# Cross-attention and a block-quantised FFN on eight cores: the attention's split bf16 products become fp32 products in row and column tiles

## Chip, cores and metric

One Trainium2 chip, all 8 cores. Each core works alone on 512 of the 4096 tokens, with no communication. The metric is the device time of the slowest core in microseconds, median over runs.

## What is computed

For each of 4 batches with 1024 tokens of width 256, and a context of 77 keys:

```python
x = x + xattn(layernorm(x), ctx, Wq, bq, Wk, bk, Wv, bv, Wo, bo)   # 16 heads of 16
x = x + ffn(layernorm(x))
# xattn: Q, K, V projections; softmax(Q K^T / 4) V for each head; output projection
# ffn:   y = q(gelu(q(x) q(w_fc)^T + b_fc)) q(w_proj)^T + b_proj, hidden width 1024
# q(v):  blocks of 32 along the contraction share an exponent, 3 mantissa bits
```

Matmuls of the attention have to be as exact as fp32.

## The kernel before

A core holds 4 token tiles of 128 (two halves of 256), and one context. Every engine has one hand-written order of work, and waits on counting semaphores; nothing is scheduled by a program.

The order on TensorE is: zero products while the first transfers are under way (`warm`, `WARM` = 9, L377); keys (L384, fp32, 77 columns); transposes of the normalised x (L392); query projections by half and by group of 8 heads (L403, fp32, 256 columns); then the attention; the output projections by tile (L504, fp32) with a bias row product (L502); and the FFN (L533 to L596). The FFN's bias products (L548, L592) have a contraction over 3 partitions: the bias is held as three bf16 rows.

The attention before avoids fp32 products by splitting operands into a bf16 high part and a bf16 rest. `k_hi`, `k_lo`, `q_hi`, `q_lo` come from ScalarE, VectorE and a product that subtracts the high part in place (L411). GpSimd and VectorE spread the keys over heads into `kb_hi` and `kb_lo`, with zeros outside a head's 16 rows. The steps are:

- **Row maxima.** `max_scores` (L431) forms bf16 scores with tokens on partitions, 4 heads at a time: 16 units of 256 + 52 columns. VectorE reduces each (L956, `neg_max`); `max_transpose` (L437) turns them to heads x tokens (`maxT`).
- **Scores.** `scores` (L455 to L458) forms, with keys on partitions, 128 rows x 256 tokens: three bf16 products (hi.hi, lo.hi, hi.lo) and one that adds the negated maxima, with a contraction over the 16 heads (L458, `sel`). There are 20 such units; two make a fill of 512 columns that ScalarE exponentiates (L767, `prob`).
- **Values.** `pv` (L481 to L483) has the probabilities stationary and the values moving, in three bf16 products; p_hi is the upper half of the fp32 words, and VectorE forms `p_lo` = p - p_hi (L951, ten times 512 columns). Two extra value columns are ones, and give the sums of the softmax.
- **Normalising.** VectorE takes reciprocals of 16 sums a token (L962) and multiplies (L967); fp32 transposes (L494) and a copy by ScalarE (L772) give `attnT`.

Between these stand, on VectorE and GpSimd, the quantising of the FFN weights (L920, L1030, L924; L313, L316), whose results are transposed by L517, and from L974 on the second layernorm of each tile.

SyncE issues the loads in the order x (tiles 0, 1), ctx, wk, x (2, 3), wq, w_fc, select, wv, w_fc, wo; ScalarE issues bias, row_bias, const32 and const16.

Of the kernel before, what the change touches and what calls it, by code (L numbers as in the profile page):

```python
# [25 lines left out]
ALU = mybir.AluOpType  # L26
# [8 lines left out]
P = 128  # L35
# [14 lines left out]
UNITS = G * (1 + GH // 2)  # L50
VW = 2 * DH + 2
BLK = 32
# [3 lines left out]
WARM = 9  # L56
BF_AT, BO_AT, BP_AT, BV_AT = 0, HID, HID + D, HID + 2 * D
BIAS_ROWS = (HID + 3 * D) // P
MAX_ORDER = [(i, 2 * g + k) for g in range(G) for i in range(2) for k in range(2)]
# [9 lines left out]
assert 0 < REST <= SLOT and GH * SLOT == P and HB * SUB == P  # L69

CTX_COLS = KEYS + P
ID32, RMASK = 0, P
C32 = P + GH + 2
ID16, HMASK, FOLD = 0, P, P + GH
FOLD_AT = P - P // MC
NEG_ID = FOLD + 2 * P - P // MC
C16 = NEG_ID + P


def xattn_ffn(nc, x, ctx, wk, wq, wv, wo, bias, row_bias, w_fc, w_proj, const32, const16, select, out):  # L80
    es = ExitStack()
    with es:
# [7 lines left out]
        c32 = sb("c32", [P, C32])  # L90
        c16 = sb("c16", [P, C16], BF16)
        sel = sb("sel", [H, H * SLOTS], BF16)
        ident, row_mask, parity = c32[:, 0:P], c32[:, RMASK:RMASK + GH], c32[:, RMASK + GH:]
        ident_bf, head_mask, neg_ident = c16[:, 0:P], c16[:, HMASK:HMASK + GH], c16[:, NEG_ID:]
        x_in = sb("x_in", [P, NT, D])
        ctxT = sb("ctxT", [P, KC, CTX_COLS])
        wkT, wqT, wvT, woT = (sb(n, [P, KC, D]) for n in ("wkT", "wqT", "wvT", "woT"))
        b_in = sb("b_in", [P, 2, G])
# [3 lines left out]
        b_rows = sb("b_rows", [3, BIAS_ROWS * P], BF16)  # L102
        ones = sb("ones", [3, P], BF16)
# [3 lines left out]
        k_hi = sb("k_hi", [P, G, KEYS], BF16)  # L107
        k_lo = sb("k_lo", [P, G, KEYS], BF16)
        kb_hi = sb("kb_hi", [P, G, GH * SLOTS], BF16)
        kb_lo = sb("kb_lo", [P, G, GH * SLOTS], BF16)  # L110
        v_main = sb("v_main", [P, PAIRS, VW])
        v_rest = sb("v_rest", [P, G, GH // 2, VW])
        vm_part = [sb(f"vm_part{n}", [P, PAIRS, VW], BF16) for n in range(2)]
        vr_part = [sb(f"vr_part{n}", [P, G, GH // 2, VW], BF16) for n in range(2)]

# [14 lines left out]
        q_hi = sb("q_hi", [P, G, TOK], BF16)  # L130
        q_lo = sb("q_lo", [P, G, TOK], BF16)
        neg_max = sb("neg_max", [P, NT, H], BF16)
        maxT = sb("maxT", [H, TOK], BF16)
# [73 lines left out]
        def max_bank(u, s):  # L207

            return MX0 + s % 2 if u else SC0 + s % 4
# [160 lines left out]
        def _(pe):  # L370
# [16 lines left out]
            def x_transpose(t):  # L387
                if t == 0:
                    pe.wait_ge(ld["c32"], 16)
# [880 lines left out]
```

## Time and profile before

| | |
|---|---|
| median of 3 runs | 74.55 us (73.64 to 75.91) |
| profiled execution, slowest core (core 1) | span 73.5 us |
| TensorE busy | 61.6 us (84%), 472 instructions |
| VectorE busy | 52.9 us (72%) |
| ScalarE busy | 36.3 us (49%) |
| GpSimd busy | 39.4 us (54%) |
| chain that ended last | PE 69%, DMA 11%, issue 6%, DVE 6%, ACT 3% |

PE is TensorE, PEld its weight loads, DVE VectorE, ACT ScalarE, POOL GpSimd, SP SyncE. A matmul's own duration includes its way through the array; matmuls overlap, so that the distance from one start to the next is what one costs. An fp32 product is two matmul instructions in the trace: L403 has 16 instructions for 8 products.

### The profile page before, as it was taken

To read this page: it belongs to the slowest core of one execution; us is meant where nothing else is said; L and a number is where in the kernel's file an instruction comes from. 1 tells how busy PE (TensorE), PEld (TensorE's weight loads), DVE (VectorE), ACT (ScalarE), POOL (GpSimd) and SP (SyncE) were. 2 spreads that over 40 slices of the span, in tenths; PEclk is the share of its full clock that TensorE was granted. 3 is DMA by queue.
4 is the path that set the end of the run, shared out by engine and by line. 5 is a ranking of instruction groups with operands and counts; after the bars stand their busy time and mean duration, and the time that the engine had idled before them with its cause. 6 is when DMAs were issued, how large, how long until landed. Compare 5 with 4: busy or idle time off the path is not lost.

```text
span 73.5 us, 1678 instructions; the slowest of 8 cores (70.1 to 73.5 us)
## 1 busy us (share of the span) xinstructions
PE 61.6 (84%) x472; PEld 38.1 (52%) x472; DVE 52.9 (72%) x127; ACT 36.3 (49%) x75; POOL 39.4 (54%) x57
## 2 busy tenths in 40 slices
PE   0990069799999996999999999999999989997950
PEld 0320066677476752565466567786725313675730
DVE  2000536877979199999938999888779999999130
ACT  4200005125622776126432566787996859886900
POOL 5100222979505599997294995389873264673000
PEclk9999855555899999999999999999999999999999
DMA  0368998930078000000000000000000000002222
GB/s 0 86 127 255 275 213 195 385 142 1 5 210 366 9 0 0 0 0 9 0 9 0 0 0 0 0 0 9 0 0 4 0 0 0 0 9 71 71 71 71
DMA packets 2600, 4.76 MB, mean 65 GB/s; under 512 B 514, under 2 KB 1424, under 8 KB 2464
## 3 DMA queue, kind: packets, MB, share of 16 engines
q1 hardware_dynamic: 2132, 4.46, 20.4%
q10 hardware_dynamic: 460, 0.21, 1.1%
q8 instruction: 4, 0.07, 0.3%
q14 instruction: 4, 0.03, 0.2%
HBM read 4.13 MB, written 0.52 MB: 63 GB/s over the span
## 4 chain that ended last, share of the span: by engine, by line
PE 69%; DMA 11%; issue 6%; DVE 6%; ACT 3%; SPq 1%; DVEq 0%; ACTq 0%
DMA wkT<-wk 11%; PE ps L403 8%; PE ps L504 6%; PE ps L458 5%; PE ps L596 4%; PE ps L431 4%; PE ps L550 4%; PE ps L455 3%; PE ps L584 3%; PE ps L481 3%; PE ps L384 3%; PE ps L456 2%; PE ps L457 2%; PE ps L548 2%; PE ps L517 2%
## 5 line engine op out<-in xcount | busy, mean ns | idle before, releaser
L767 ACT ACTIVATE prob<-ps 128x512 f32<-128x512 f32 x10 | 6.0, 597 | 8.9 <-PE ps L458 8.8
L951 DVE TENSOR_TENSOR p_lo<-prob 128x512 bf16<-128x512 f32 x10 | 10.1, 1026 | 0.0
L956 DVE TENSOR_REDUCE neg_max<-ps 128x4 bf16<-128x308 f32 x16 | 6.8, 468 | 2.5 <-PE ps L431 2.5
L258 POOL TENSOR_TENSOR rstd<-mv,neg_half 128x1 f32<-128x1 f32 (+1 forms) x6 | 3.6, 608 | 9.0 <-DVE mv L941 6.7
L219 POOL TENSOR_TENSOR hq<-hid,h_mag 128x768 bf16<-128x768 f32 (+1 forms) x4 | 5.5, 1372 | 5.4 <-DVE h_mag L924 5.4
L403 PE MATMUL ps<-xnT,wqT 128*128 128x256 f32 x16 | 6.0, 525 | 0.6 <-ACT xnT L745 0.6
L313 POOL TENSOR_TENSOR wf_nat<-wf_nat,w_mag 128x512 f32<-128x512 f32 x4 | 4.6, 1156 | 3.3 <-DVE w_mag L924 3.3
L313 POOL TENSOR_TENSOR wp_nat<-wp_nat,w_mag 128x512 f32<-128x512 f32 x4 | 4.6, 1158 | 2.8 <-DVE w_mag L924 2.8
L458 PE MATMUL ps<-maxT,sel 16*128 16x256 bf16 x20 | 5.6, 278 | 0.0
L384 PE MATMUL ps<-ctxT,wkT 128*128 128x77 f32 x8 | 2.0, 423 | 4.3 <-DMA wkT<-wk 4.3
L788 ACT ACTIVATE hid<-ps 128x512 f32<-128x512 f32 x8 | 4.8, 601 | 1.5 <-PE ps L550 1.4
L455 PE MATMUL ps<-q_hi,kb_hi 128*128 128x256 bf16 x20 | 5.5, 276 | 0.0
L931 DVE BATCH_NORM_STATS2 stats<-x_in 128x6 f32<-128x256 f32 x4 | 1.5, 418 | 5.5 <-DMA x_in<-x 5.5
L457 PE MATMUL ps<-q_hi,kb_lo 128*128 128x256 bf16 x20 | 5.5, 272 | 0.0
L456 PE MATMUL ps<-q_lo,kb_hi 128*128 128x256 bf16 x20 | 5.4, 272 | 0.0
L377 PE MATMUL ps<-idle 128*128 128x512 bf16 x9 | 3.7, 592 | 1.9 <-DVE idle L1087 1.9
L920 DVE TENSOR_REDUCE h_mag<-hid 128x16 f32<-128x512 f32 x8 | 5.2, 675 | 0.0
L751 ACT ACTIVATE k_hi<-ps,b_in 128x77 bf16<-128x77 f32 x2 | 0.7, 326 | 9.3 <-PE ps L384 9.3
L431 PE MATMUL ps<-kb_hi,q_hi 128*128 128x256 bf16 (+1 forms) x32 | 4.4, 246 | 0.9 <-DVE neg_max L956 0.7
L810 ACT ACTIVATE hqT<-ps 128x512 bf16<-128x512 bf16 x8 | 4.7, 596 | 0.9 <-PE ps L584 0.9
L316 POOL TENSOR_TENSOR wf_q<-wf_nat,w_mag 128x512 bf16<-128x512 f32 x4 | 4.7, 1182 | 0.6
L316 POOL TENSOR_TENSOR wp_q<-wp_nat,w_mag 128x512 bf16<-128x512 f32 x4 | 4.7, 1180 | 0.6
(129 smaller groups left out, 172.0 us busy)
## 6 DMA issues: line engine op xcount, KB each, us to landing
wf_nat<-w_fc SPq DMA_DIRECT2D x2, 512.0 KB, 9.7
wp_nat<-w_proj SPq DMA_DIRECT2D x1, 1024.0 KB, 5.1
x_in<-x SPq DMA_DIRECT2D x2, 256.0 KB, 7.5
out<-y SPq DMA_DIRECT2D x4, 128.0 KB, 1.8
wkT<-wk SPq DMA_DIRECT2D x1, 256.0 KB, 7.8
wqT<-wq SPq DMA_DIRECT2D x1, 256.0 KB, 9.2
wvT<-wv SPq DMA_DIRECT2D x1, 256.0 KB, 8.3
woT<-wo SPq DMA_DIRECT2D x1, 256.0 KB, 8.8
```

The costliest lines, as they stand in the source:

```text
L219: return engine.tensor_tensor(hq[:, t, cols].rearrange("p (b k) -> p b k", k=BLK), hid[:, t, cols].rearrange("p (b k) -> p b k", k=BLK), h ...
L313: g.tensor_tensor(w, w, m, ALU.add).then_inc(s_wadd, 1)
L316: g.tensor_tensor(dst, w, m, ALU.subtract).then_inc(s_wq, 1)
L403: i = mm(ps[:, Q0 + n, 0:HALF], wqT[:, k, n * P:(n + 1) * P], xnT[:, k, half(u)], start=(k == 0), stop=(k == KC - 1))
L431: last = mm(dst[:, :, keys], q_hi[:, c // 2, tok(2 * u + i)], k[:, 4 * (c % 2):4 * (c % 2) + 4, :], start=True, stop=True)
L455: mm(dst, kb_hi[:, g, cols], q_hi[:, g, half(u)], start=True, stop=False)
L456: mm(dst, kb_hi[:, g, cols], q_lo[:, g, half(u)], start=False, stop=False)
L457: mm(dst, kb_lo[:, g, cols], q_hi[:, g, half(u)], start=False, stop=False)
L458: i = mm(dst, sel[:, at:at + P], maxT[:, half(u)], start=False, stop=True)
L767: a(prob[:, u, 2 * f:2 * f + 2, :].rearrange("p a n -> p (a n)"), ps[:, SC0 + (5 * u + f) % 2, :], ACT.Exp, scale=DH ** -0.5).then_inc(s_e ...
L951: v.tensor_tensor(p_lo[:, u, units, :], prob[:, u, units, :], p_hi[:, u, units, :], ALU.subtract).then_inc(s_plo, 1)
L956: v.tensor_reduce(neg_max[:, 2 * u + i, 4 * c:4 * c + 4], ps[:, max_bank(u, s), 0:4 * KEYS].rearrange("p (h k) -> p h k", h=4), AX.X, ALU. ...
```

## The change

Everything from the projections to `attnT` is computed another way; the FFN's steps stay, except for the bias rows.

- **Keys and queries** stay fp32 (`kb`, `kr`, `q`); the splits, their products (L411) and the steps on three engines that made them are gone. Each group of 32 partitions (two heads, a "pair") is used as a row tile: stationary and moving operand are 32 partitions high. `kb` holds each key twice, masked for the one or the other head of the pair.
- **Row maxima**: for a tile of 128 tokens, 2 groups x 4 row tiles of 154 columns, each row tile into its own bank, at first for whole tiles (`max_scores`), then in parts of two row tiles (`max_scores_part`).
- **Scores**: the first 64 keys in `scores_main`, row tiles again, 4 banks at once; the remaining 13 keys of all 8 heads of a group in `scores_rest`, full height. The negated maxima are added by bf16 selector products.
- **Sums and values**: the probabilities move now, and the values are stationary. `attend_main` writes 32 output partitions for each of 4 fills (column tiles); `attend_rest` is full width. The sums come from products with selectors `sum_rest`, `sum_main` that place 4 ways of 128 tokens in one block of 128 x 128. There is one reciprocal of 128 x 128 per half, spread back by 4 products (`spread`), and `normalise` writes `attnT` directly. `p_lo`, the transposes L494 and the copies L772 are gone.
- **Selectors and constants**: GpSimd builds the fp32 identity, the selectors and repeated contexts from a constant of 48 KB, ahead of its first square root. The large constants (195 KB) and `select` (40 KB) are no longer loaded, and ctx shrinks from 205 to 80 KB.
- **Loads**: x in three pieces (tile 0, tile 1, tiles 2 and 3); the last follows wk and wq. ctx is issued by ScalarE.
- **Bias rows** are padded with zeros from 3 to 128 partitions, so their products have full height.
- **Zero products**: `WARM` is 20, and `fill` puts 4 or 6 products of 240 zero columns at eight places on TensorE.

```diff
-WARM = 9
+WARM = 20
+IDLE = 240
...
+            for t in range(2):
+                sp.dma_start(x_in[:, t, :], x[:, t, :]).then_inc(ld[f"x{t}"], 16)
+            for name, dst, src in (("wk", wkT[:, :, :], wk), ("wq", wqT[:, :, :], wq), ("x23", x_in[:, 2:4, :], x[:, 2:4, :]),
+                                   ("wf0", wf_nat[:, 0:HID], w_fc[:, 0:HID]), ("wv", wvT[:, :, :], wv),
...
+            def fill(n, bank, start=True):
+
+                for _ in range(n):
+                    mm(ps[:, bank, 512 - IDLE:], idle[:, 0:P], idle[:, 0:IDLE], start=start, stop=True, skip_group_check=True)
...
+            def max_products(t, parts, bank):
+
+                for g in range(G):
+                    for j in parts:
+                        rows = slice(j * BLK, (j + 1) * BLK)
+                        i = mm(ps[:, bank + j - parts[0], g * 2 * KEYS:(g + 1) * 2 * KEYS], q[rows, g, tok(t)],
+                               kb[rows, g, :, :].rearrange("p k i -> p (k i)"), start=True, stop=True)
+                i.then_inc(s_ms, 1)
...
+            def scores_main(u):
...
+                for g in range(G):
+                    cols = slice(g * HALF, (g + 1) * HALF)
+                    for n, (keys, against) in enumerate(((kb[:, g, 0:MAIN, :], q[:, g, half(u)]), (sel_main[:, g, :, :], maxT[:, half(u)]))):
+                        for j in range(GP):
+                            rows = slice(j * BLK, (j + 1) * BLK)
+                            i = mm(ps[:, FILL_BANK[MAIN_FILLS[u][j]], cols], keys.rearrange("p k i -> p (k i)")[rows, :], against[rows, :], start=(n == 0), stop=(n == 1))
...
+            def attend_main(u):
+
+                pe.wait_ge(s_exp, exps_to(MAIN_FILLS[u][-1]))
+                for v in range(WAYS):
+                    for j, x in enumerate(MAIN_FILLS[u]):
+                        i = mm(ps[j * BLK:(j + 1) * BLK, PV0 + 1, 0:P], sum_main[:, v, :, :, :].rearrange("p r w i -> p (r w i)"), way(u, x, v),
+                               start=False, stop=(v == WAYS - 1), skip_group_check=True)
+                i.then_inc(s_sum, 1)
+                for g in range(G):
+                    for j, x in enumerate(MAIN_FILLS[u]):
+                        i = mm(ps[j * BLK:(j + 1) * BLK, PV0, g * HALF:(g + 1) * HALF], v_main[:, GP * g + j, :], prob[:, x, g, :],
+                               start=False, stop=True, skip_group_check=True)
+                i.then_inc(s_pv, 1)
...
-            def p_low(u, f):
-                dve.wait_ge(s_exp, 5 * u + f + 1)
-                units = slice(2 * f, 2 * f + 2)
-                v.tensor_tensor(p_lo[:, u, units, :], prob[:, u, units, :], p_hi[:, u, units, :], ALU.subtract).then_inc(s_plo, 1)
...
+            def reciprocal_sums(u):
+                dve.wait_ge(s_sum, u + 1)
+                v.reciprocal(rsum[:, u, :], ps[:, PV0 + 1, 0:P]).then_inc(s_rcp, 1)
```

The order of work moves at three places. On TensorE, from the row maxima of the first half to the scores of the first half, before (units of one key block each; L458 is the selector product):

```order
L431 MATMUL ps<-kb_hi,q_hi 128x4x64
L431 MATMUL ps<-kb_hi,q_hi 128x4x13
L455 MATMUL ps<-q_hi,kb_hi 128x256
L456 MATMUL ps<-q_lo,kb_hi 128x256
L457 MATMUL ps<-q_hi,kb_lo 128x256
L458 MATMUL ps<-maxT,sel 128x256
```

and the same place now:

```order
L439 MATMUL ps<-kb,q 128x154 x8
L431 MATMUL ps<-xnT,wqT 128x256 x4
L405 MATMUL ps<-idle 128x240 x4
L439 MATMUL ps<-kb,q 128x154 x8
L660 MATMUL ps<-b_rows,ones 128x256
L662 MATMUL ps<-wvT,ctx_main 128x256 x2
L439 MATMUL ps<-kb,q 128x154 x4
L466 MATMUL ps<-consts,neg_max 128x128 x2
L481 MATMUL ps<-q,kb 128x256 x4
L481 MATMUL ps<-maxT,sel_main 128x256 x4
```

All maxima of a half's first two tiles now stand ahead of its scores in two large pieces, and the scores of four fills come in one piece. On TensorE, from the last scores of the second half to the first output projections, now:

```order
L481 MATMUL ps<-q,kb 128x256 x4
L481 MATMUL ps<-maxT,sel_main 128x256 x4
L481 MATMUL ps<-q,kb 128x256 x4
L481 MATMUL ps<-maxT,sel_main 128x256 x4
L523 MATMUL ps<-prob,sum_main 32x128 x16
L528 MATMUL ps<-prob,v_main 32x256 x8
L405 MATMUL ps<-idle 128x240 x6
L537 MATMUL ps<-rsum,spread 128x128 x4
L550 MATMUL ps<-b_rows,ones 128x256
L552 MATMUL ps<-woT,attnT 128x256 x2
```

where before `pv` and `scores` alternated by fill (L481 to L483 here are the three bf16 value products):

```order
L437 MATMUL ps<-c,neg_max 16x128 x2
L455 MATMUL ps<-q_hi,kb_hi 128x256
L456 MATMUL ps<-q_lo,kb_hi 128x256
L457 MATMUL ps<-q_hi,kb_lo 128x256
L458 MATMUL ps<-maxT,sel 128x256
L481 MATMUL ps<-vm_part,prob 128x34
L482 MATMUL ps<-vm_part,prob 128x34
L483 MATMUL ps<-vm_part,p_lo 128x34
```

The values and sums of a half now come after all its scores, and a reciprocal on VectorE stands between them and the projections. On VectorE, from the first layernorm of tiles 0 and 1 on, now:

```order
L929 BN_STATS stats<-x_in 128x6 x2
L934 BN_AGGR mv<-stats 128x2 x2
L939 TENSOR_SCALAR mv<-mv 128x2
L929 BN_STATS stats<-x_in 128x6 x2
L915 TENSOR_SCALAR xn<-x_in,mv,rstd 128x256 x2
L934 BN_AGGR mv<-stats 128x2 x2
L939 TENSOR_SCALAR mv<-mv 128x2
L1063 SCALAR_TENSOR_TENSOR kb<-ps,consts 128x154 x2
L915 TENSOR_SCALAR xn<-x_in,mv,rstd 128x256 x2
L950 TENSOR_REDUCE neg_max<-ps 128x4x4
L918 TENSOR_REDUCE w_mag<-wf_nat 128x32
L950 TENSOR_REDUCE neg_max<-ps 128x4x4
```

The statistics of tiles 2 and 3 (the second L929) moved ahead of the centring of tiles 0 and 1 (the first L915), which before stood directly behind its own square root.

## Rows read from the trace of the kernel before

**Rows 1.** Cores: span from first to last instruction, mean granted clock.

```profile
core 1: 73.5 us, clock 0.930
core 6: 70.1 us, clock 0.951
```

**Rows 2.** Windows, core 1: length, busy us of each engine (instructions), PEclk, DMA.

```profile
9.89:17.08 7.19, 6.56 (x21) 5.24 (x22) 5.17 (x14) 1.89 (x5) 4.44 (x9) 0.50 0.74 218
17.08:25.53 8.45, 8.28 (x53) 5.78 (x51) 5.91 (x12) 4.20 (x11) 4.41 (x6) 0.90 0.35 126
25.53:52.60 27.07, 26.05 (x272) 16.84 (x270) 24.48 (x54) 15.33 (x28) 20.67 (x23) 1.00 0.01 2
52.60:73.50 20.90, 16.92 (x125) 9.04 (x122) 15.37 (x42) 13.58 (x32) 7.90 (x10) 1.00 0.08 26
```

**Rows 3.** Chain of waits, core 1: start, us, what.

```profile
1.95 7.81 DMA wkT<-wk
...
13.33 3.75 PE ps L403 x8
...
22.50 0.58 PE ps L611 x4
...
51.55 1.06 PE ps L504 x4
```

**Rows 4.** TensorE timeline, core 1: first score product, and one unit.

```profile
25.53 0.27 PE L455 MATMUL ps<-q_hi,kb_hi 128*128 128x256 bf16 x1
...
29.41 0.27 PE L455 MATMUL ps<-q_hi,kb_hi 128*128 128x256 bf16 x1
29.52 0.27 PE L456 MATMUL ps<-q_lo,kb_hi 128*128 128x256 bf16 x1
29.63 0.27 PE L457 MATMUL ps<-q_hi,kb_lo 128*128 128x256 bf16 x1
29.83 0.28 PE L458 MATMUL ps<-maxT,sel 16*128 16x256 bf16 x1
30.04 0.31 PE L431 MATMUL ps<-kb_hi,q_hi 128*128 128x256 bf16 x2
```

**Rows 5.** One group of TensorE instructions: busy us, mean ns, idle before.

```profile
L548 PE MATMUL ps<-b_rows,ones 3*128 3x512 bf16 x8 | 3.0, 380 | 0.4 <-ACT xqT L776 0.2
```

**Rows 6.** TensorE timeline of core 6, up to the first query projection.

```profile
1.88 4.00 PE L377 MATMUL ps<-idle 128*128 128x512 bf16 x9 [1.88 <-DVE idle L1087]
7.27 1.09 PE L384 MATMUL ps<-ctxT,wkT 128*128 128x77 f32 x8 [1.40 <-DMA wkT<-wk]
...
9.86 3.75 PE L403 MATMUL ps<-xnT,wqT 128*128 128x256 f32 x8 [1.07 <-DMA wqT<-wq]
```

**Rows 7.** DMA issues: KB each, us from issue to landing.

```profile
wqT<-wq SPq DMA_DIRECT2D x1, 256.0 KB, 9.2
```

**Rows 8.** SyncE timeline, core 1: issue of wq.

```profile
2.89 1.04 SPq L239 DMA_DIRECT2D wqT<-wq  x1
```

**Rows 9.** Groups of VectorE instructions, by form.

```profile
L951 DVE TENSOR_TENSOR p_lo<-prob 128x512 bf16<-128x512 f32 x10 | 10.1, 1026 | 0.0
...
L920 DVE TENSOR_REDUCE h_mag<-hid 128x16 f32<-128x512 f32 x8 | 5.2, 675 | 0.0
L920 DVE TENSOR_REDUCE w_mag<-wf_nat 128x32 f32<-128x1024 f32 x2 | 2.4, 1212 | 0.0
...
L967 DVE TENSOR_TENSOR attn<-ps,rsum 128x256 f32<-128x256 f32 x4 | 1.7, 415 | 0.0
...
L962 DVE RECIPROCAL rsum<-ps 128x16 f32<-128x16 f32 x4 | 1.0, 257 | 1.6 <-PE ps L483 1.5
```

**Rows 10.** GpSimd timeline, core 1: root, copy, memset.

```profile
1.59 0.33 POOL L263 MEMSET v_main<- 128x272 f32 x1
...
8.75 0.72 POOL L258 TENSOR_TENSOR rstd<-mv,neg_half 128x2 f32<-128x2 f32 x1 [6.67 <-DVE mv L941]
10.29 0.20 POOL L305 COPY v_main<-c 128x16 f32<-128x16 f32 x1 [0.82 <-DMA c<-const]
```

More of the change, by code:

```diff
@@ new lines, in scores_rest @@
+            def scores_rest(u):
+                if u:
+                    pe.wait_ge(s_mTc, 2)
+                    pe.wait_ge(s_mx, 6)
+                else:
+                    pe.wait_ge(s_sel, 2)
+                    pe.wait_ge(s_kr, G)
+                    pe.wait_ge(s_vr, 1)
+                for g in range(G):
+                    dst = ps[:, FILL_BANK[REST_FILL[u]], g * HALF:(g + 1) * HALF]
+                    mm(dst, kr[:, g, :, :].rearrange("p h s -> p (h s)"), q[:, g, half(u)], start=True, stop=False)
+                    i = mm(dst, sel_rest[:, g * GH:(g + 1) * GH, :].rearrange("p h s -> p (h s)"), maxT[:, half(u)], start=False, stop=True)
+                i.then_inc(s_sc, 1)
@@ new lines, in way, with attend_rest @@
+            def way(u, x, v):
+                return prob[:, x, v % G, (v // G) * P:(v // G + 1) * P]
+            def attend_rest(u):
+                x = REST_FILL[u]
+                pe.wait_ge(s_exp, exps_to(x))
+                if u:
+                    pe.wait_ge(s_attn, 2)
+                else:
+                    pe.wait_ge(s_sums, 3 * WAYS)
+                    pe.wait_ge(s_vm, 2)
+                for v in range(WAYS):
+                    mm(ps[:, PV0 + 1, 0:P], sum_rest[:, v, :, :, :, :].rearrange("p j r w i -> p (j r w i)"), way(u, x, v), start=(v == 0), stop=False, skip_group_check=True)
+                for g in range(G):
+                    mm(ps[:, PV0, g * HALF:(g + 1) * HALF], v_rest[:, g, :, :].rearrange("p h d -> p (h d)"), prob[:, x, g, :], start=(g == 0), stop=False, skip_group_check=True)
@@ L497, in wo_project, with spread_reciprocals @@
+            def spread_reciprocals(u):
+                pe.wait_ge(s_rcp, u + 1)
+                for v in range(WAYS):
+                    at = (v % G) * HALF + (v // G) * P
+                    i = mm(ps[:, PV0 + 1, at:at + P], spread[:, v, :, :, :].rearrange("p j i d -> p (j i d)"), rsum[:, u, :], start=True, stop=True)
+                i.then_inc(s_bc, 1)
             def wo_project(t):
@@ L636, in _ @@
             q_project(1, 0)
[L637 to L638 removed]
             q_project(1, 1)
+            fill(4, 6)
+            max_scores(1)
             values_inputs()
             values_main()
+            max_scores_part(2, 0)
             max_transpose(0)
+            scores_main(0)
             values_rest()
[L644 to L648 removed]
@@ L668, in _ @@
[L668 to L683 removed]
+            max_scores_part(2, 1)
+            scores_rest(0)
+            max_scores_part(3, 0)
@@ L684, in _ @@
+            pe.wait_ge(s_vm, 2)
+            fill(4, 6)
+            max_scores_part(3, 1)
+            attend_rest(0)
+            max_transpose(1)
+            fill(4, 1)
+            scores_rest(1)
+            scores_main(1)
+            attend_main(0)
+            fill(6, 0)
+            spread_reciprocals(0)
             wo_project(0)
-            for f in range(1, 4):
-                pv(2, f)
+            wo_project(1)
+            attend_rest(1)
+            attend_main(1)
             weight_transpose(0, 0)
-            pv(2, 4)
```

645 lines of the change are left out of this document (261 added, 384 removed).

## Prediction

> **What bounds the kernel now.** I read the cores first: they span from 70.1 to 73.5 us, and the slowest one is measured [rows 1]. Then the windows: TensorE is the engine that has no room. From the first score product (25.53) to the end of the last output projection (52.6) it is busy 26.05 of 27.07 us; VectorE stands behind it with 24.48, ScalarE with 15.33 [rows 2]. The chain of waits says the same: it runs through the transfer of wk (7.81 us), then nearly all on TensorE [rows 3]. Two things stand out. From 9.89 to 17.08 the granted clock is 0.50: products run at 1.2 GHz, and the eight instructions of the first two query projections take 3.75 us (0.47 each), where the four of an output projection at full clock take 1.06 (0.265 each) [rows 2, 3]. And a unit of scores takes 0.63 us, from 29.41 to 30.04, of which its three bf16 products start 0.11 apart, while the selector product, only 16 rows high, starts 0.20 after the one before and holds the next one off for 0.21 [rows 4]: about 0.1 us is lost on the way into and out of a lower tile.
>
> Prices at full clock, per product: fp32 with 256 columns 2 x 0.265 = 0.53; fp32 with 128 columns 2 x 0.145 = 0.29 (four instructions in 0.58) [rows 3]; bf16 with 256 columns 0.11 [rows 4]. I sum against the profiled execution's 73.5 us, in four stages. The median of the runs is 74.55, so 1.05 is added at the end.
>
> **Stage A, up to the second query projection (ends 17.08 before).** The transfers ahead of the third x piece shrink. Before, wq was the fifth on SyncE, issued at 2.89 and landed 9.2 later, at 12.1 [rows 7, 8]; up to it 1229 KB lay in that queue and 204 KB in ScalarE's. Now x23 is fifth with 1024 KB, and 135 KB are in the other. The first window's transfers go at 218 GB/s [rows 2], so 274 KB less are 1.1 us: x23 lands at about 11.0. It gates the centring of tiles 0 and 1, since its statistics stand ahead of it on VectorE. From there: statistics 0.75, centring 0.73, last transpose, copy by ScalarE and hand-offs about 1.1 together: the projections start at 13.6, against 13.33. GpSimd is the other gate: after its constant has landed it makes 14 copies ahead of its first root, which at 0.20 to 0.33 each [rows 10] take about 3.3 us; on a core whose transfers are as late as core 1's that ends near 10.5, so the root is at 11.2 and costs nothing. Whether the clock holds is the point. Core 6 ran its key products at full clock (1.09 us, at 7.27) behind 9 zero products, and had fallen to 0.47 an instruction at 9.86 after idling 1.4 and 1.07 us [rows 6]. Twenty zero products last some 2.5 us longer than nine, up to the keys, and eight fills bridge the next gap. I take the clock as held: 8 x 0.265 = 2.1, so A ends at 15.7. **-1.4** (if not held, 17.35: +0.3).
>
> **Stage B, to the first score product (8.45 us before)** [rows 2]. The reductions become larger: two rows give 1.05 ns an element beyond a fixed part (675 ns for 512, 1212 for 1024) [rows 9], so 1232 elements take 1.43. Chain: copy of q 0.6; maxima products 0.55 to 1.2 (below); reduction 1.4; the weights' block maximum 1.2, which covers the next products; reduction 1.4; transposes, copy, hand-offs 1.0. That is 6.45: **-2.0**.
>
> **Row and column tiles.** No row shows unlike tiles side by side. Four products of a group read different partitions and write different banks or partitions; the bounds are one after the other (0.53 each) and four at once (0.53 together). The lone half-width rows are no help: both L611 instructions of a product use one tile, at 0.145 each [rows 3]. I take the end with four at once: nothing they read or write is shared, and the full-width rows show that neither reading an operand nor writing PSUM holds a stream back beyond its 0.265. Whoever takes the other end gets the last rival. The Trainium skill (TensorEngine Tiling, Theoretical Speedup) says up to 4 times for a small dimension of 32; no run here shows it yet.
>
> **Stage C, scores to last output projection (27.07 before).** TensorE work, four at once:
> - scores_main, twice: 2 groups x (0.53 + 0.11) = 1.28, so 2.56; scores_rest, twice 1.28, 2.56
> - three maxima parts, two tiles abreast: 4 x 0.145 = 0.58 each, 1.74
> - values_rest 0.11 + 1.06 = 1.17
> - attend_rest, twice: 4 x 0.29 + 2 x 0.53 = 2.22, so 4.44; attend_main, twice: 4 x 0.29 + 2 x 0.53, so 4.44
> - spread, twice 4 x 0.29, so 2.32; output projections 4 x 1.17 = 4.68; transposes of weights and maxima 1.2
> - changes of tile shape: some 10 outside waits, at 0.1 [rows 4], 1.0
>
> Sum 26.1. What waits are added: VectorE's chain of reduction, block maximum, reduction (0.78 + 1.2 + 0.78) holds the fourth maxima part about 0.8; maxT 0.6; the product of factors (0.42, L967) stands between spread and projection, 0.6 and 0.2; fills beyond the waits they lie in 0.4. Sum 28.7: **+1.6**. The ten p_lo steps (10.1 us of VectorE, 1.03 each) [rows 9] go without shortening this sum, since TensorE is the bound; they make room for the block maxima. The reciprocal of 128 columns is unpriced. Its rows give 257 ns for 16 columns and, for a product over 256, 415 [rows 9]: between 0.3 us and 8 x 0.257 = 2.06. I take 1.2, the middle. It lies behind the value products and fills of 1.06 + 0.6 (second half: 1.06 + a weight transpose 0.5), and costs nothing; at 2.06 it costs about 0.5 a half. (VectorE: DVE Perf Modes in the Trainium skill has the divide repeat 8 times; an estimate from that is 128 x 8 / 0.96 = 1.07 us.)
>
> **Stage D, the FFN and the end (20.90 before).** The eight bias products L548 (380 ns each for 512 columns) [rows 5] and four of 256 columns are 3 rows high; full height saves the change of shape, by the price of the selector product 0.1 on one side at least [rows 4], 1.2 in all. TensorE is busy 16.9 of the 20.9 us [rows 2], so not all of it shows: I take **-0.8** (bounds 0 and 1.2). VectorE's work after the last projection is unchanged.
>
> Sum: 73.5 - 1.4 - 2.0 + 1.6 - 0.8 = 70.9, and with 1.05 it is **72.0 us**, faster by 3.4%.
>
> **Rivals.**
> - *Passes block the tiles (slower).* An fp32 product is two instructions on one tile. If they start strictly in order, the second pass waits for the first, and the next tile's first pass stands behind it: each product then costs one instruction's time instead of a quarter of two. Per half, scores_main goes from 1.28 to 2 x (4 x 0.265 + 0.11) = 2.34, sums from 1.16 to 16 x 0.145 = 2.32, values from 1.06 to 8 x 0.265 = 2.12: +3.3 a half, 6.6; with 0.6 in stage B 72.0 + 7.2 = 79.2. It decides once the second-pass wait is over a third of this. For it: the two instructions per product in the rows, and starts in order everywhere in the timeline. Against: an instruction that streams 256 fp32 columns twice needs 512 / 2.4 = 213 ns at the granted clock and costs 265 [rows 3], so the stream leaves gaps, and nothing shows that another tile's stream has to wait for it. The Trainium skill (TensorE: Matmul & The Clock Gate, Part 3) says that matmuls keep their program order at start and end; whether tiles side by side suffer from that with two passes no row shows. Chance 0.17.
> - *Weight loads set the pace in row tiles (slower).* A load of 128 fp32 columns bounds the 77-column keys at about 0.12 an instruction (L384 on core 6, 1.09 for eight) [rows 6]. If loads of the four tiles follow each other, scores_main costs 16 x 0.12 + 0.2 = 2.1 a half and maxima 16 x 0.12 = 1.9 a tile, not 0.6: 1.6 + 0.4 x 3 + 1.4 = about +4.2, 76. Chance 0.09.
> - *The clock is not held.* Then stage A gains nothing (+1.7 against the sum) and maxima and transposes up to about 18.5 run at half: 74.0, no change. For it: core 6's fall after short idling. Chance 0.11.
> - *No tiles side by side at all.* Scores +2 x 3.8, sums +2 x 3.5, values +2 x 3.2, maxima +7: 72 + 28 = 100. Chance 0.03.
>
> **Chances and range.** The forecast itself has 0.60, with its own range of 69 to 74 from the gate of x23 (1 us either way), the waits in C (1 us) and the reciprocal (1.0); 0.56 of it lies under 73.06. A measurement of this kernel can tell about 2% from no change. With a third of the clock rival and small parts of others: faster 0.60, same 0.14, slower 0.26. The range goes from 68.5 to 79.5, and leaves out the worst of the second-pass rival, the last, and a small part below.
>
> **What would show it.** A: first query projections at 0.265 an instruction, starting near 13.6 on a late core; PEclk at 1.0 through 18 us. Tiles: in scores_main, eight instructions with starts a few tens of ns apart in fours (right), 0.265 apart (second rival case), 0.12 apart (loads). C: from first score to last projection 28 to 29 us. Reciprocal near 1.2 and TensorE not idle before L537. The prediction is wrong if scores to projections take over 31 us, or if the root of tiles 0 and 1 on GpSimd is later than the statistics of tiles 2 and 3.

## The result and the profile after

The changed kernel takes 80.17 us (median of 4 runs, 79.79 to 80.63) where the kernel before takes 74.98 beside it: a ratio of 1.082, 95% interval 1.049 to 1.115. It is slower, and lies above the range of the prediction. Some executions of a kernel run slower than its others, mostly with one die at a lower clock: the ratios and the medians of the experiments leave them out, and of the traces of experiments 4 and 10, which are of such executions, only rows that do not hang on it are read.

The cores after, beside [rows 1]: span, and mean granted clock.

```profile
core 6: 73.6 us, clock 1.000
core 7: 78.4 us, clock 0.935
```

The windows of the slowest core, core 7, cut where [rows 2] cut core 1 before (first query projections, up to the first score product, up to the last output projection, the end), with the third stage in three pieces: length, busy us of each engine, PEclk, DMA share, GB/s.

```profile
13.77:17.52 3.75, 3.75 (x9) 2.92 (x10) 0.05 (x1) 0.47 (x1) 1.42 (x5) 0.50 0.48 119
17.52:25.81 8.29, 7.54 (x69) 5.61 (x69) 4.98 (x6) 3.15 (x8) 0.00 (x0) 0.93 0.23 97
25.81:47.38 21.57, 20.00 (x231) 15.10 (x235) 11.25 (x23) 6.30 (x12) 12.70 (x13) 1.00 0.01 3
47.38:52.60 5.22, 2.81 (x40) 2.10 (x32) 1.77 (x5) 4.06 (x6) 4.79 (x7) 1.00 0.00 0
52.60:56.48 3.88, 3.79 (x13) 2.88 (x14) 1.99 (x8) 1.46 (x3) 1.69 (x4) 0.56 0.00 0
56.48:78.40 21.92, 15.33 (x133) 9.78 (x129) 15.43 (x43) 14.10 (x33) 8.40 (x10) 1.00 0.07 25
```

By the prediction's four stages:

| stage | before | forecast | after |
|---|---|---|---|
| A, end of the second query projection | 17.08 | 15.7 | 17.52 |
| B, to the first score product | 8.45 | 6.45 | 8.29 |
| C, to the last output projection | 27.07 | 28.7 | 30.67 |
| D, to the end | 20.90 | 20.1 | 21.92 |
| span | 73.5 | 70.9 | 78.4 |

No stage came out as forecast, and the misses are about alike, 1.8 to 2.0 us each. VectorE has indeed been emptied: in the middle of C it is busy 11.25 of 21.57 us, where it was 24.48 of 27.07 [rows 2]. Yet two stretches stand out: 5.22 us in which TensorE is busy 2.81, and 3.88 us behind them in which it is at work, but at a granted clock of 0.56.

The chain of waits of after, core 7, beside [rows 3]: start, us, what.

```profile
2.88 7.13 DMA x_in<-x
...
48.98 1.28 ACT L801
...
52.13 0.42 DVE attnT L969
...
53.05 1.71 PE ps L552 x4
...
54.97 1.51 PE ps L552 x4
```

The chain leaves TensorE at 48.28, behind the last values, for ScalarE: the copy of the attended values (48.37), then a table load (48.98). Three timelines show why: TensorE, VectorE and ScalarE of core 7, around 50 us (start, us, engine, line, what; in brackets the idle time before and who ended it).

```profile
48.63 1.12 PE L537 MATMUL ps<-rsum,spread 128*128 128x128 f32 x8
...
52.69 0.36 PE L550 MATMUL ps<-b_rows,ones 128*128 128x256 bf16 x1 [2.50 <-DVE attnT L969]
52.84 1.92 PE L552 MATMUL ps<-woT,attnT 128*128 128x256 f32 x4
```

```profile
47.51 0.96 DVE L962 RECIPROCAL rsum<-ps 128x128 f32<-128x128 f32 x1 [1.37 <-PE ps L523]
...
51.80 0.42 DVE L918 TENSOR_REDUCE x_mag<-xc 128x8 f32<-128x256 f32 x1 [3.31 <-ACT xc L809]
52.13 0.74 DVE L969 TENSOR_TENSOR attnT<-attended,ps 128x256 f32<-128x256 f32 x2
```

```profile
48.37 0.60 ACT L789 ACTIVATE attended<-ps 128x512 f32<-128x512 f32 x1 [6.64 <-PE ps L528]
48.98 1.28 ACT L801 ACT_TABLE_LOAD   x1
50.28 1.02 ACT L798 ACTIVATE wfT<-ps 128x1024 bf16<-128x1024 bf16 x1
51.20 0.50 ACT L809 ACTIVATE xc<-x,mv 128x256 f32<-128x256 f32 x1
```

The factors for the last two output projections (L969) need the spread products and the attended copy. In the first half they start 1.17 us after the first spread product (40.76, 41.93), which would be 49.8 here; they start at 52.13. In VectorE's program they stand behind the block maximum of the second normalisation (L918); that wants the centred tile (L809) from ScalarE; and in ScalarE's program the centring stands behind the attended copy, which waits 6.64 us for the last values, a table load and a weight copy. So a row that belongs to the FFN holds the attention's last step, TensorE is idle 2.50 us, and the four products behind it take 1.92 us from 52.84 (recorded), against 1.03 where the clock is whole. All eight cores show the 2.50; on cores 3 and 6 the products behind it keep the whole clock.

The tiles do run side by side. TensorE of core 7 at the first scores, eight instructions (four fp32 products, one in each row tile) and the selector products behind them:

```profile
25.81 0.71 PE L481 MATMUL ps<-q,kb 32*128 32x256 f32 x8 [0.73 <-ACT maxT L781]
26.32 0.32 PE L481 MATMUL ps<-maxT,sel_main 32*128 32x256 bf16 x4
```

Eight instructions have 0.51 us (25.81 to 26.32), 0.064 each; of the output projections, which use the whole array, each has 0.22 (0.87 for four in the chain of the first half).

### The profile page after: what moved, and what is told of

Same layout as the page of the kernel before. It is cut to its first block, busy times and chain, and to the rows that moved or that the text cites. A ratio compares the mean times of both kernels' runs of the same rounds, so it can differ in the third digit from the quotient of the medians.

```text
span 78.4 us, 1707 instructions; the slowest of 8 cores (73.6 to 78.4 us)
## 1 busy us (share of the span) xinstructions
PE 62.6 (80%) x526; PEld 43.0 (55%) x526; DVE 40.5 (52%) x100; ACT 31.9 (41%) x67; POOL 38.0 (48%) x73
## 4 chain that ended last, share of the span: by engine, by line
PE 54%; DVE 12%; DMA 9%; issue 9%; ACT 9%; SPq 2%; DVEq 0%; ACTq 0%
DMA x_in<-x 9%; PE ps L431 7%; PE ps L552 6%; PE ps L439 6%; PE ps L481 3%; PE ps L496 3%; PE ps L523 3%; PE ps L514 3%; PE ps L405 2%; PE ps L528 2%; PE ps L647 2%; PE ps L516 2%; DVE h_mag L918 2%; DVE xq L1014 2%; DVE hq L228 2%
## 5 line engine op out<-in xcount | busy, mean ns | idle before, releaser
L400 PE MATMUL ps<-idle 128*128 128x512 bf16 x20 | 6.0, 470 | 1.9 <-DVE idle L1077 1.9
L950 DVE TENSOR_REDUCE neg_max<-ps 128x16 bf16<-128x1232 f32 x2 | 2.9, 1441 | 6.7 <-PE ps L439 6.7
L552 PE MATMUL ps<-woT,attnT 128*128 128x256 f32 x16 | 5.6, 494 | 0.0
L918 DVE TENSOR_REDUCE h_mag<-hid 128x16 f32<-128x512 f32 x8 | 5.3, 679 | 0.4 <-ACT hid L805 0.2
L439 PE MATMUL ps<-kb,q 32*128 32x154 f32 x64 | 4.8, 315 | 0.5 <-DVE neg_max L956 0.5
L929 DVE BATCH_NORM_STATS2 stats<-x_in 128x6 f32<-128x256 f32 x4 | 1.6, 422 | 6.9 <-DMA x_in<-x 6.9
L405 PE MATMUL ps<-idle 128*128 128x240 bf16 x32 | 5.1, 294 | 0.0
L400 PEld LDWEIGHTS ps<-idle 128*128 128x128 bf16 x20 | 2.3, 117 | 5.1 <-issue 3.8
L431 PEld LDWEIGHTS ps<-xnT,wqT 128*128 128x128 f32 x16 | 4.0, 260 | 1.9 <-issue 1.2
L600 PE MATMUL ps<-wfT,xqT 128*128 128x512 bf16 x16 | 4.7, 378 | 0.0
L773 ACT ACTIVATE k_rest<-ps,consts 128x13 f32<-128x13 f32 x2 | 0.5, 274 | 10.2 <-DVE kb L1063 10.2
L647 PE MATMUL ps<-wpT,hqT 128*128 128x256 bf16 x32 | 4.6, 273 | 0.0
L439 PEld LDWEIGHTS ps<-kb,q 32*128 32x128 f32 x64 | 3.4, 184 | 2.2 <-issue 2.2
```

The source lines that it names most:

```text
L400: mm(ps[:, PV0, :], idle[:, 0:P], idle[:, :], start=True, stop=True)
L405: mm(ps[:, bank, 512 - IDLE:], idle[:, 0:P], idle[:, 0:IDLE], start=start, stop=True, skip_group_check=True)
L431: i = mm(ps[:, Q0 + n, 0:HALF], wqT[:, k, n * P:(n + 1) * P], xnT[:, k, half(u)], start=(k == 0), stop=(k == KC - 1))
L439: i = mm(ps[:, bank + j - parts[0], g * 2 * KEYS:(g + 1) * 2 * KEYS], q[rows, g, tok(t)], kb[rows, g, :, :].rearrange("p k i -> p (k i)"), ...
L552: i = mm(dst, attnT[:, n, tok(t)], woT[:, n, :], start=False, stop=(n == G - 1))
L600: i = mm(dst, xqT[:, t, k, :], wfT[:, k, cols], start=False, stop=(k == KC - 1))
```

## Experiments

**1. The block maximum behind the factors.** On VectorE only:

```diff
-            ln2_block_max(0)
             normalise(2)
             normalise(3)
+            ln2_block_max(0)
```

> The changed kernel with one row moved on VectorE: the second layernorm's first block maximum now stands behind the normalising of tiles 2 and 3, not ahead of it. Theory 1, a wait in program order: normalising waited 2.5 us for ScalarE's centred tile though its own inputs were there, and the clock fell behind that gap. Then it starts near 50.0 on the core that had it at 52.1, the clock stays at 1.0, the last two projections take 2.0 us instead of 3.9, and the time is 76 us (-4). Rival, the FFN's own inputs are as late: the quantised x of tile 0 comes from GpSimd at 54.8 whatever TensorE does, the first FFN product moves by under 1.5 us, and the time is 78.7 us or more.

Measured: 77.66 us, ratio 1.042 (1.029 to 1.055): 2.5 us less than the changed kernel, between the theory's 76 and the rival's 78.7. TensorE of core 7:

```profile
49.33 0.27 PE L550 MATMUL ps<-b_rows,ones 128*128 128x256 bf16 x1 [0.23 <-DVE attnT L969]
...
53.61 0.27 PE L583 MATMUL ps<-consts,xq 128*128 128x128 bf16 x2 [1.73 <-POOL xq L356]
...
55.17 1.06 PE L600 MATMUL ps<-wfT,xqT 128*128 128x512 bf16 x2
```

The wait is 0.23 instead of 2.50, but 1.73 us of it come back as the next wait, for GpSimd's xq, and now the fall of the clock lies behind that one (L600: 1.06 where it is 0.59 at the whole clock). The cause of the 2.50 is confirmed, and a second late chain stands behind it.

**2 and 3. The chains behind it.** GpSimd was late because the magnitudes of the last weight half (L922) stood behind the first residual on VectorE; ScalarE's centring stood behind the table load. Each edit is added to the one before:

```diff
             weight_block_max(1, 1)
+            weight_scale(1, 1)
+            weight_magnitudes(1, 1)
             normalise(0)
             normalise(1)
-            weight_scale(1, 1)
             residual1(0)
             ln2_stats(0)
-            weight_magnitudes(1, 1)
```

> As e1_normalise_first, and the last block exponents of the FFN weights (two VectorE rows of 0.17 us) stand ahead of the first normalising instead of behind the first residual. Theory 1: GpSimd, which idles 5.8 us for them, starts its last three weight quarters 2 us sooner (near 42.6 instead of 44.9), and its roots follow; the time goes down by another 0.3 to 1 us, since the centring on ScalarE stays the later input. Rival (GpSimd sets the start of the FFN): all 2 us appear, 74 to 77 us depending on e1.

```diff
             exp(9)
+            ln2_centre(0)
+            ln2_centre(1)
             attended_copy(1)
...
             weight_copy(0, 0)
-            ln2_centre(0)
             ln2_divide(0)
-            ln2_centre(1)
```

> As e2_weights_early, and ScalarE centres tiles 0 and 1 ahead of the second copy of the attended values, of the table load (1.28 us) and of the first weight copy (1.0 us). Theory 1 and the GpSimd rival agree that a chain of ScalarE, VectorE, GpSimd is behind the first quantised x; this run says how much: centred at 46 instead of 51.7, quantised x of tile 0 at about 53 instead of 54.8, time 1 to 2 us below e2, near 74.5. If TensorE alone set the time: no change against e2.

Measured: 76.92 (ratio 1.030, 1.013 to 1.046), then 76.46 (1.021, 1.000 to 1.042). The first is as expected; the second stays 2 us above the 74.5 that was expected of it. Neither step alone is beyond its interval; the three together are 3.7 us. TensorE's wait for xq is 1.69 us in the first and 0.54 in the second (core 0).

**4. The front: order on VectorE.** The changed kernel with the centring of tiles 0 and 1 ahead of the statistics of tiles 2 and 3:

```diff
-            ln1_stats(1)
             ln1(0)
+            ln1_stats(1)
```

> The changed kernel with the statistics of tiles 2 and 3 put back behind the centring of tiles 0 and 1, as before the change. Theory A (the gate of the third x piece costs stage A): the centring starts near 9.6 instead of 10.8, the first query projections near 12.7 instead of 13.8, and the gap before them shrinks enough that more cores keep the clock: 79 us or less, down to 77 where the clock holds. Rival (wq or the clock decide): under 0.5 us.

Measured: 78.57 (77.99 and 79.14), ratio 1.054 (1.028 to 1.080): 1.6 less than the changed kernel. Its interval meets that of the changed kernel (1.049 to 1.115), but all five executions (77.99 to 79.14) lie below all four of the changed kernel (79.79 to 80.63). The time is as Theory A said, its reason is not: on cores 0 to 3 the projections start 0.9 us sooner on the mean, the gap before them does not shrink (0.86 to 3.44 us, 0.45 to 1.20 in the changed kernel), and yet all four keep the clock in them, where one did.

**5. The front: order on ScalarE.** What else is in the way shows on ScalarE of core 7, after:

```profile
12.52 0.56 ACT L773 ACTIVATE k_rest<-ps,consts 128x13 f32<-128x13 f32 x2 [10.19 <-DVE kb L1063]
12.97 0.65 ACT L767 ACTIVATE xnT<-ps 128x256 f32<-128x256 f32 x2
```

The copies that the query projections wait for (L767) stand behind the copies of the rest keys (L773), and those wait for VectorE's kb (L1063, from 12.05), which stands behind the statistics and the centring. The changed kernel with only this turned:

```diff
+            x_copy(0)
+            x_copy(1)
             rest_keys(0)
             rest_keys(1)
-            x_copy(0)
-            x_copy(1)
```

> The changed kernel with the front edit alone: ScalarE's copies of tiles 0 and 1 (line 767) ahead of the copies of the rest keys (line 773). With it the query projections start about 1 us earlier (near 12.5 instead of 13.8) on a clock that has more chance to be whole. Theory (the tail's 2.5 us wait and half clock behind it stand as they are): 77.5 to 79 us, ratio 1.04; the end of the second query projection on most cores near 15.5 to 16.5 in place of 17.5. Rival (the front is given back at the tail, since what waits there is set by the weights): 80 us.

Measured: 76.05 (75.37 to 76.40), ratio 1.015 (1.005 to 1.024), below the expected band: 4.1 us from two rows. TensorE at the first query projections, core 0 of after, core 7 of after and core 7 of this kernel, one fence for each:

```profile
13.76 1.97 PE L431 MATMUL ps<-xnT,wqT 128*128 128x256 f32 x8 [1.20 <-ACT xnT L767]
```

```profile
13.77 3.75 PE L431 MATMUL ps<-xnT,wqT 128*128 128x256 f32 x8 [0.58 <-ACT xnT L767]
```

```profile
11.35 1.97 PE L431 MATMUL ps<-xnT,wqT 128*128 128x256 f32 x8 [0.21 <-ACT xnT L767]
```

After, three cores (0, 4, 6) ran them at the whole clock (2.4 GHz) and five met the half one in them; here all eight take 1.96 or 1.97. So the rows moved give the earlier start and up to 1.8 us of clock. That it is the shorter gap (0.21 to 0.28 us on all cores) that holds the clock is likely and not shown: in experiment 4 four cores held it over longer gaps. The tail's 2.50 us wait is there unchanged, so front and tail are separate losses: 4.1 and 3.7 us.

**6. Front and tail together.** Edits 1 to 5, eight calls moved in all:

> As e3_centre_early, with the statistics of tiles 2 and 3 behind the centring of tiles 0 and 1, and with ScalarE copying the transposed x of tiles 0 and 1 ahead of the rest keys, which wait for VectorE. Theory 1 (program order): the copies start about 1.1 us sooner besides the 1.2 us of the statistics, the first query projections at about 11.5 to 12.5, and because the gap in front of them shrinks the clock holds on most cores: 73 to 74 us. Rival (the arrival of wq and wk decides): less than 1 us under e3_centre_early, 75.5.

Measured: **71.64 us** (71.55 to 72.59), ratio 0.965 (0.948 to 0.981), 8.5 less than the changed kernel and below the 73 to 74 expected. All eight cores have a mean granted clock of 1.000 and spans from 68.6 to 71.1. The moved calls take nothing out of the computation and add nothing.

**7. One row more.** ScalarE's division of tile 0 ahead of the first weight copy, on top of 6:

```diff
-            weight_copy(0, 0)
             ln2_divide(0)
+            weight_copy(0, 0)
```

> e8_front_freed with ScalarE's division of tile 0 (line 814) one row earlier, ahead of the first weight copy (line 798, 1.02 us). GpSimd's product at 48.53 waited 1.82 us for it, TensorE 0.54 us for GpSimd at the first transposes of the FFN. Theory: the wait of TensorE goes, the weight copy ends 0.5 us later and nothing waits for it: 71.1 us, ratio 0.958. Rival: the later weight copy holds TensorE's next transposes for want of a bank, so no gain: 71.6 us.

Measured: 72.0 (71.46 to 72.31), ratio 0.958 (0.950 to 0.966). TensorE's wait for xq went from 0.54 to 0.41, and the next one, for ScalarE's xqT, from 0.66 to 0.79 on most cores; the time is that of kernel 6 (the one of experiment 6) within what can be told.

**8. Are the zero products worth anything?** The changed kernel with 9 ahead instead of 20 and none at the seven places in the waits (32 products), then kernel 6 with the same edit. Nothing of the result depends on them.

```diff
-WARM = 20
+WARM = 9
...
-                for _ in range(n):
+                for _ in range(0):
```

> The changed kernel with 9 zero products at the start as before the change, and none in the waits. Theory: the zero products buy little on the slowest core, since its clock falls anyway in front of the first query projections; without them keys and maxima run at half clock on more cores and the slow stretch of the front ends later, 80.5 to 82.5 us. Rival (zero products only take TensorE time): 32 of 0.1 us that stand in waits cost nothing, so no change, or up to 1 us faster. If they carry the front's clock on all cores: 83 us or more.

> The kernel with the five rows moved (e8_front_freed, 71.6 us) with 9 products on zeros ahead in place of 20 and none in the waits. Nothing of the result depends on them. Theory A (they hold the clock, now that all gaps are short): without them the second halves or the front fall to half clock, 74 to 76 us. Theory B (as in the changed kernel itself, where taking them away moved the median by 0.1 us, they cost as much on TensorE's queue as they give): 71 to 72 us. What tells them apart is the granted clock in the stretch of the maxima and the query projections.

Measured: 80.11 against 80.17 for the first, no change, as the rival said; 75.37 (two executions; ratio 1.022, 1.010 to 1.035) against 71.64 for the second. In the kernel whose waits are long they bring nothing that can be measured; in the one with short waits they are worth some 3.7 us, and all ten executions without them (74.67 to 77.22) lie above all four with them. TensorE of the second kernel, without them, core 5, and windows of it:

```profile
8.66 1.96 PE L412 MATMUL ps<-ctxT,wkT 128*128 128x77 f32 x8 [2.79 <-DMA wkT<-wk]
12.10 3.75 PE L431 MATMUL ps<-xnT,wqT 128*128 128x256 f32 x8 [0.62 <-ACT xnT L767]
...
29.95 0.80 PE L439 MATMUL ps<-kb,q 32*128 32x154 f32 x8 [1.06 <-DVE neg_max L956]
```

```profile
12.00:16.00 4.00, 3.90 (x10) 3.11 (x11) 1.28 (x4) 1.07 (x4) 2.86 (x8) 1.00 0.58 212
...
32.00:34.00 2.00, 2.00 (x7) 1.28 (x6) 1.68 (x3) 0.00 (x0) 1.86 (x3) 0.50 0.00 0
```

The first query projections take 3.41 to 3.75 on all eight cores (1.97 with 20 zero products ahead and those in the waits). On cores 1, 2 and 5 the clock falls once more behind the waits for the maxima and maxT (here to 0.50 from 32 to 34 us), where the gap of 1.06 before L439 is 0.55 with zero products; these three are the slowest (72.5 to 73.7, the others 70.2 to 71.0). Theory A holds.

**9. Tiles side by side, or one after the other?** The chief rival said that an instruction's second pass holds the next tile off. The changed kernel has the tile as the inner loop; here it is the outer one, for maxima, sums and values, while the scores (L481) stay as a control:

```diff
-                for v in range(WAYS):
-                    for j, x in enumerate(MAIN_FILLS[u]):
+                for j, x in enumerate(MAIN_FILLS[u]):
+                    for v in range(WAYS):
```

> The changed kernel with the loops of maxima, sums and values turned, so that the products of one tile follow each other and the tiles change last; scores_main is left as it is, for comparison. Theory (tiles run side by side when neighbours in program order use different tiles): sums_main goes from 1.0 us a half to about 16 x 2 x 0.11 = 3.5, values from 0.9 to about 3.4, maxima from 0.74 to about 2.1 a tile; TensorE takes about 2 x 5 + 4 x 1.3 = 15 us more, and the time is 92 to 96 us. Rival (the products are short for another reason, such as narrow stationary operands): no change in those rows and 80 us.

Measured: 82.74 (82.50 to 82.79), ratio 1.109 (1.082 to 1.137), far below the 92 to 96 of the theory. The groups of instructions after (busy us, mean ns of one | idle before), and then of this kernel; PEld is the weight load:

```profile
L439 PE MATMUL ps<-kb,q 32*128 32x154 f32 x64 | 4.8, 315 | 0.5 <-DVE neg_max L956 0.5
L481 PE MATMUL ps<-q,kb 32*128 32x256 f32 x32 | 2.5, 400 | 0.7 <-ACT maxT L781 0.7
L523 PE MATMUL ps<-prob,sum_main 128*32 128x128 f32 x64 | 2.2, 276 | 0.0
L523 PEld LDWEIGHTS ps<-prob,sum_main 128*32 128x32 f32 x64 | 1.6, 109 | 0.6 <-issue 0.6
L528 PE MATMUL ps<-prob,v_main 128*32 128x256 f32 x32 | 2.1, 379 | 0.0
```

```profile
L523 PE MATMUL ps<-prob,sum_main 128*32 128x128 f32 x64 | 4.9, 276 | 0.0
L439 PE MATMUL ps<-kb,q 32*128 32x154 f32 x64 | 4.9, 315 | 0.6 <-DVE neg_max L956 0.6
L523 PEld LDWEIGHTS ps<-prob,sum_main 128*32 128x32 f32 x64 | 4.4, 109 | 0.6 <-issue 0.6
L528 PE MATMUL ps<-prob,v_main 128*32 128x256 f32 x32 | 2.9, 384 | 0.0
L481 PE MATMUL ps<-q,kb 32*128 32x256 f32 x32 | 2.5, 400 | 0.7 <-ACT maxT L781 0.7
```

With neighbours in unlike tiles a sum instruction has 0.034 us of its own (2.2 / 64), with neighbours in the same tile 0.077. So for sums and values the order of the loops is worth 2.6 us by the median. It is less than one tile after the other would cost: 0.077 is still below the 0.114 that an instruction of 128 columns has in the full-width spread products (0.91 us for eight in the chain), so even in this order tiles overlap in part. And what sets the 0.077 is not shown: the weight loads of the sums, 1.6 us in sum before, are 4.4 here, so that their queueing for one tile is as good a cause as the products' own passes. The maxima do not care, which was not expected; that row tiles run abreast rests on the score instructions above, not on this run.

**10. The bias rows.** The changed kernel with 3 rows of them again, then the kernel before with 128 (125 of them zero), the one part of the change that no other needs:

```diff
-                mm(dst, ones[:, :], b_rows[:, BO_AT:BO_AT + D], start=True, stop=False)
+                mm(dst, ones[0:3, :], b_rows[0:3, BO_AT:BO_AT + D], start=True, stop=False)
```

> The changed kernel with all bias products 3 rows high again. Theory: the padding saved about 0.1 us on each side of a bias product, and also the pace of the products behind it (the output projections cost 0.265 us an instruction before and 0.215 now, the 512-column FFN products 0.27 and 0.215): then both paces return to 0.265 and 0.27 here, and the time goes up by about 1.5 us, to 81.7. Rival (the pace has to do with the core or the layout of the other change): paces stay at 0.215, time +0.5 us or less.

```diff
-        b_rows = sb("b_rows", [3, BIAS_ROWS * P], BF16)
-        ones = sb("ones", [3, P], BF16)
+        b_rows = sb("b_rows", [P, BIAS_ROWS * P], BF16)
+        ones = sb("ones", [P, P], BF16)
```

> One part of the change alone, on the kernel before: the bias rows and the rows of ones have 128 rows instead of 3 (125 of them zero), so the products of biases (lines 502, 548, 592, 609, 616) read all rows; one more memset on GpSimd. Theory (a product that accumulates behind a 3-row product runs at 0.265 us an instruction in place of 0.215): the output projections go from 1.06 to 0.87 us for four, in all four tiles, likewise the values, so 1 to 1.5 us faster at whole clock: 73.5 us, ratio 0.98. Rival (padding has no effect of its own, the pace comes from the rest of the new layout): 75.0 us and 1.06 as before.

Measured: for the first 80.06 in one execution, against 80.17 (the four left out took 81.86 to 82.96, and no ratio could be given), so what the padding is worth to the changed kernel's time cannot be told; for the kernel before with the padding 72.68 (72.14 to 72.90), ratio 0.966 (0.957 to 0.975). TensorE at an output projection, core 0 of the first, core 0 of the second:

```profile
39.93 1.13 PE L552 MATMUL ps<-woT,attnT 128*128 128x256 f32 x4
40.99 0.28 PE L550 MATMUL ps<-b_rows,ones 3*128 3x256 bf16 x1
```

```profile
39.24 1.03 PE L506 MATMUL ps<-woT,attnT 128*128 128x256 f32 x4
```

```profile
L613 PE MATMUL ps<-wvT,ctxT 128*64 128x128 f32 x8 | 0.7, 274 | 0.0
```

Four products behind a 3-row product are spaced 0.265 apart (1.06 in the chain [rows 3]), behind a 128-row one 0.22; and the eight value instructions of two column halves (last fence, a group of the padded kernel), which ran in two runs of 0.58 [rows 3], ran together in 0.7. The same padding that the prediction priced at 0.8 us in stage D is worth 1.6 us (72.68 against the 74.25 measured beside it) to 2.5 us (by the ratio) to the kernel before, and by its windows not in D. Core 0: first score product to last output projection, then the end (before, core 1: 27.07 and 20.90 [rows 2]).

```profile
22.30:48.55 26.25, 25.11 (x268) 16.26 (x267) 24.78 (x53) 15.09 (x27) 20.78 (x23) 1.00 0.01 2
48.55:69.40 20.85, 15.11 (x124) 9.55 (x124) 15.50 (x43) 13.55 (x33) 8.37 (x12) 1.00 0.08 26
```

TensorE's busy time in D fell by 1.8, the length of D by 0.05, so TensorE does not set it. C gave 0.8 and B (7.6 on core 0, 14.71 to 22.30) 0.9, together 1.7. In C the cores of a run agree to 0.1 us, so that core 0 may stand beside core 1; what lies ahead of B, where cores differ by their transfers, was not taken apart. The same two windows of kernel 7, core 0:

```profile
21.08:47.94 26.86, 24.92 (x280) 18.94 (x281) 14.65 (x32) 11.47 (x20) 18.42 (x21) 1.00 0.01 2
47.94:69.90 21.96, 15.38 (x132) 9.82 (x129) 16.20 (x46) 14.61 (x35) 9.20 (x12) 0.99 0.07 25
```

With the long waits out of the way, the new attention takes 26.86 where the old one, padded, takes 26.25, and TensorE is busy as long (24.92, 25.11); D is 1.1 longer. What it gains it gains ahead of the scores (they start at 21.08, against 22.30). The two kernels (72.0 or 71.64, and 72.68) cannot be told apart, since the intervals of their ratios (0.950 to 0.966, 0.957 to 0.975) overlap. One trial is missing: all eight cores of the kernel before ran their first query projections in 3.75 us, at half the clock, and no run gives that kernel the zero products too.

## Why the prediction was wrong

The forecast was 72.0, the time 80.17. The span missed by 7.5 (78.4 against 70.9); the other 0.7 is the distance of the median from the profiled span, 1.8 here and 1.05 before. Neither of its two signs of being wrong came: C took 30.67, under the 31, and GpSimd's root ended (9.56) ahead of the statistics (10.10). They watched one stage and one engine, while every stage lost.

- **Stage A (+1.8).** GpSimd's root cost nothing, as said. The step that failed is "I take the clock as held": five of eight cores lost it in the projections (1.8 us on core 7). The start looks right (13.77 against 13.6), by luck: the transfer landed at 10.01 and not 11.0 (274 KB at 218 GB/s are nearer 1.3 us than the 1.1 of the sum, and the rest is unexplained), and the way from there to the projections took 3.76 us and not 2.6. "Last transpose, copy by ScalarE and hand-offs about 1.1 together" overlooked that this copy stands behind the rest keys; turned round, the start is 11.35 on the same core and all eight hold the clock. The rival "the clock is not held", at 0.11, was priced by core 6 alone, where all eight cores before had run these products in 3.75 us.
- **Stage B (+1.8).** The step that failed is the chain: it goes through VectorE alone. VectorE's reductions are as forecast (1.44 each against 1.4), but TensorE's queue has transposes (1.06 at the half clock's end), six and four zero products (1.2 in the chain), and the second pair of query projections (1.99) ahead of the second maxima: it is busy 7.54 of the 8.29 us. At a whole clock in kernel 7 the stage is still 7.70 (13.38 to 21.08). The forecast of 6.45 is not reached in this order even with the waits gone.
- **Row and column tiles.** Right, and the boldest step: eight score instructions start within 0.51 us (25.81 to 26.32; forecast 0.53). Experiment 9 shows that sums and values owe part of their pace to the order of the loops.
- **Stage C (+2.0).** The prices: sums of 32 instructions 1.01 (forecast 1.16), reciprocal 0.96 (1.2) and hidden as said, maxima 0.73 a part (0.58), a projection 0.97 (1.17, since the padding speeds what stands behind it). The failed step is the list "what waits are added: ... the product of factors stands between spread and projection, 0.6 and 0.2". The second is 2.50 and has the half clock behind it, some 1.7 more (the last two projections with their bias rows 3.79 us, the first two 2.11). The list went through data, not through the two programs: which instruction stands in front of the factor on VectorE, and in front of that one's source on ScalarE. Against the forecast that is 4.0 too little, and the stage missed by only 2.0, since products and other waits were priced 2 too high: without both losses the stage is 26.86 (kernel 7), not 28.7.
- **Stage D (+1.8).** The step that failed is "saves the change of shape, ... I take -0.8". The padding does save TensorE time (1.8 in D, experiment 10), but TensorE does not set the length of D; B and C had the gain. D instead grew, by the wait of 1.48 for the first transposed xq (0.22 before) and one of 1.00 for a later xq (0.35 before):

```profile
58.97 0.38 PE L598 MATMUL ps<-b_rows,ones 128*128 128x512 bf16 x1 [1.48 <-ACT xqT L793]
```

- **The rivals.** "Passes block the tiles" named 79.2, and the time is 80.17, but its mechanism is refuted: it put the loss at 3.3 us a half in scores, sums and values, which take 1.30 to 1.37, 1.01 and 0.86 to 0.91 a half, where it wanted 2.34, 2.32 and 2.12. A time that fits is no proof of a cause. "Weight loads set the pace" and "no tiles side by side" fall with the same rows. The actual case, an in-order program of VectorE or ScalarE with an FFN row ahead of an attention row, was on no list. With the five edits the time is 71.64, near the forecast of 72.0; but the stages are not the forecast's (by kernel 7 A ends 2.3 earlier and C is 1.8 shorter, B 1.3 and D 1.9 longer), so that this is no proof of its sum either.

## What to carry to other kernels

When a change lets an engine run ahead of the rest, read that engine's program around every hand-off: for each wait, what stands in front of the waited-for instruction in its own queue, and in front of its source in the next, since eight calls in the wrong order cost more here (8.5 us) than the rewrite of the attention gave once they were moved (about 3). Try zero products in the gaps of TensorE again once the gaps are short: the same ones were worth nothing with waits of 2.5 us and some 3.7 us without. And try the smallest part of a rewrite on the old kernel first; here padding the bias rows alone gave what the whole gave with its order put right, within what can be told.

## What the runs showed of the hardware

- A 3-row product slows the fp32 products that accumulate behind it: 0.265 us an instruction of 256 columns against 0.22 behind a 128-row product, in both kernels (experiment 10).
- Column tiles can start out of program order. All 32 sum instructions of a half stand ahead of the values in the program of experiment 9's kernel, and TensorE of its core 6 has:

```profile
38.78 2.13 PE L523 MATMUL ps<-prob,sum_main 128*32 128x128 f32 x29
40.65 0.43 PE L528 MATMUL ps<-prob,v_main 128*32 128x256 f32 x3
40.76 0.38 PE L523 MATMUL ps<-prob,sum_main 128*32 128x128 f32 x2
```

Values start at 40.65, sums, earlier in the program, at 40.76; all eight cores show it. They are probably of unlike tiles (the rows do not name the tile). The Trainium skill (TensorE: Matmul & The Clock Gate, Part 3) says that matmuls keep program order in start and end; these records differ, and the measurement decides.

- Idle time alone does not tell whether the clock falls. In the front of the changed kernel core 7 waited 0.85, 1.11 and 0.58 us (keys, transposes, projections) and ran the projections at half the clock; core 0 waited 0.40, 1.08 and 1.20, a little more in all, and kept it. In experiment 4's kernel cores 1 and 3 waited 2.62 and 3.44 us in front of the projections and ran them in 1.97. In the tail of the changed kernel the same wait of 2.50 cost cores 3 and 6 no clock; the six others did lose it.
- A granted clock of 1.00 in the front can stand over products at half speed: in experiment 8, core 5, the window from 12 to 16 us shows 1.00 while eight query instructions take 3.75 us, as at 0.50 in [rows 2]. That core's keys took 1.96, against 1.01 to 1.09 with a risen clock, so by its rows it had not risen yet; core 3 of the same run, whose keys took 1.09, ran the same projections in 3.75 and shows 0.50 in them. In a front, read the clock from what an instruction takes.
